# Twenty spare matmuls per quad on TensorE ahead of two waits, in a two-layer graph network

**Profile.** The page is one execution under the profiler, slowest core; times in us unless marked ns, Lnnn a source line. Parts: engine busy times, 40 slices in busy tenths (PEclk is TensorE's granted clock), DMA queues, the critical chain, the costliest instruction groups (busy, mean ns, idle before and its releaser), DMA issues. The chain is left out here.

```text
span 3140.3 us, 57474 instructions
## 1 busy us (share of the span) xinstructions
PE 2402.6 (77%) x19350; PEld 2036.1 (65%) x19350; DVE 1839.2 (59%) x6709; ACT 930.5 (30%) x1703; POOL 1584.3 (50%) x1632
## 2 busy tenths in 40 slices
PE   5567866877778678777776778877777877869997
PEld 5456655666666566566665666656666666369995
DVE  5566665666666666666666566666666667560004
ACT  2233323333332333333333333323333333430003
POOL 5455555555555555555555555555555553420001
PEclk8777677677676776776667776677677778789999
DMA  6344444344445434434443444443444443358882
GB/s 222 103 129 151 118 128 139 110 146 151 122 128 152 140 108 151 147 112 140 152 127 120 150 123 126 151 142 108 150 151 117 134 149 96 128 226 306 302 299 76
DMA packets 169700, 465.60 MB, mean 148 GB/s; under 512 B 98976, under 2 KB 113568, under 8 KB 147715
## 3 DMA queue, kind: packets, MB, share of 16 engines
q1 hardware_dynamic: 118578, 359.66, 34.3%
q0 software_dynamic: 50176, 102.86, 12.2%
q10 hardware_dynamic: 692, 0.04, 0.0%
HBM read 360.69 MB, written 101.70 MB: 147 GB/s over the span
## 5 line engine op out<-in xcount | busy, mean ns | idle before, releaser
L556 POOL DMA_INDIRECT gath<-P_d,src_i x1540 | 1460.7, 949 | 1099.9 <-DVE pre L628 495.8
L704 PE MATMUL ps_cnt<-edgeK,edgeL 128*128 128x250 bf16 (+1 forms) x3136 | 659.4, 377 | 432.2 <-ACT counts L763 240.8
L690 PE MATMUL ps_pre<-wc,eT 128*128 128x128 f32 x3136 | 800.2, 380 | 84.0 <-issue 54.9
L690 PEld LDWEIGHTS ps_pre<-wc,eT 128*128 128x128 f32 x3136 | 656.3, 257 | 147.6 <-issue 100.3
L704 PEld LDWEIGHTS ps_cnt<-edgeK,edgeL 128*128 128x128 bf16 x3136 | 353.5, 122 | 583.3 <-issue 341.7
L618 DVE TENSOR_SCALAR edgeK<-iotaK,key 128x500 bf16<-128x500 f16 (+1 forms) x1568 | 667.4, 485 | 0.0
L628 DVE TENSOR_TENSOR pre<-ps_pre,gath 128x512 f32<-128x512 f32 x392 | 267.9, 684 | 666.4 <-remote 584.7
L763 ACT ACTIVATE counts<-ps_cnt 128x1000 bf16<-128x1000 f32 x392 | 406.1, 1036 | 757.0 <-remote 583.5
L723 PE MATMUL ps_sum<-edgeN,h 128*128 128x40 f32 x3136 | 508.6, 316 | 65.6 <-issue 33.5
L723 PEld LDWEIGHTS ps_sum<-edgeN,h 128*128 128x128 f32 x3136 | 478.0, 230 | 98.3 <-ACT h L779 43.7
L691 PE MATMUL ps_pre<-Qw,nodeE 96*128 96x128 bf16 x1568 | 405.8, 259 | 25.7 <-issue 24.9
(11 more groups left out here) (139 smaller groups left out, 1234.2 us busy)
## 6 DMA issues: line engine op xcount, KB each, us to landing
eT<-eT SPq DMA_DIRECT2D x56, 1792.0 KB
A_d<-counts SPq DMA_DIRECT2D x56, 1568.0 KB
A_c<-A_d SPq DMA_DIRECT2D x56, 1568.0 KB, 8.0
rel_b<-rel_d SPq DMA_DIRECT2D x56, 672.0 KB
gath<-P_d,src_i POOLq DMA_INDIRECT x1568
Qw<-Q_d SPq DMA_DIRECT2D x392, 24.0 KB
Q_d<-Qst SPq DMA_DIRECT2D x7, 672.0 KB, 5.8
xT_sb<-xT SPq DMA_DIRECT2D x7, 448.0 KB, 7.5
```

The lines of the kernel that those rows point to most:

```text
L556: pool.indirect_dma_start(gath[:, q, t * D:(t + 1) * D], None, v["P_d"], bass.IndirectOffsetOnAxis(ap=src_i[k][:, c:c + 1], axis=0)).then_ ...
L690: T.matmul(o, eT[k][:, e0:e0 + P], wc[:], start=True, stop=False)
L704: last = T.matmul(o[:, :, w0:w0 + w], edgeL[x][:, j, 0:P], r, start=(j == 0), stop=(j == QT - 1 and q == 0), skip_group_check=True)
```

**Old kernel.**

| what | value |
|---|---|
| time, median of 3 runs (lowest to highest) | 3133.72 us (3115.71 to 3149.87) |
| profiled execution, its own time | 3142.04 us |
| profiled execution, span | 3140.3 us |
| mean granted clock of PE (1 is full speed) | 0.753 |
| PE busy | 2402.6 us (77%) |
| DVE busy | 1839.2 us (59%) |
| POOL busy | 1584.3 us (50%) |
| ACT busy | 930.5 us (30%) |

**Task.**

```python
# layer 0
m_in = jnp.concatenate([h_node[src], h_node[dst], h_edge], axis=-1)
m = silu(m_in @ msg_W1 + msg_b1) @ msg_W2 + msg_b2
agg = segment_sum(m, dst)
h_new = silu(concatenate([h_node, agg]) @ upd_W1 + upd_b1) @ upd_W2 + upd_b2
x = layernorm(x + layernorm(h_node + h_new, ln_gamma, ln_beta))
# layer 1
agg = segment_sum(x[src], dst) / maximum(deg, 1)
h = relu(relu(concatenate([x, agg]) @ W1 + b1) @ W2 + b2)
x = layernorm(x + h)
```

**Patch.** PE gets a helper that issues ten bf16 matmuls (128x128 stationary, 128 columns) into a PSUM bank of their own that nobody reads. It is called twice in each quad: between the products and the sums, and between the sums and the count.

```diff
+SPARE = 10
...
+    ps_spare = ctx.enter_context(nc.psum_tensor("ps_spare", [P, 512], F32))
...
+        def keep_busy():
+
+            for _ in range(SPARE):
+                T.matmul(ps_spare[:, 0:P], identb[:], onesb[:], start=True, stop=True)
+
         def group(half, k, first=False, last=False, second=False):
             g = 2 * half + k
             for q in range(GQ):
...
                     products(s + 1, 0, k1, half1)
+                keep_busy()
                 sums(s, q, k, g, first)
+                keep_busy()
                 if q < GQ - 1:
                     count(s + 1, q + 1, k, g)
```

**Effect.** The kernel now needs 9.2% more time.

| | before | after |
|---|---|---|
| time, median (lowest to highest) | 3132.12 us (3115.71 to 3155.85), 10 runs | 3420.64 us (3398.47 to 3437.19), 10 runs |
| profiled span | 3140.3 us | 3415.8 us |
| mean granted clock of PE | 0.753 | 0.828 |
| one quad, from DVE's add to the next add (L628, after L630), mean from 220 to 2600 us | 6.62 us | 7.32 us |

The kernel became slower: ratio 1.0916, 95% interval [1.0877, 1.0956], or 288.5 us. The 0.70 us more per quad times 392 quads is 274 us, so the loss lies in the edge stage.

The account below looks back on a forecast made before the run. It took the 2560 us edge stage as partly slowed by PE's clock falling in waits, beside gathers PE can't hasten. A 150 us clock gain less some 80 us delay, net about 70 us, gave 3060 us, 8 in 10 between 2880 and 3270.

Parts of the forecast that it names:

- PE's waits taken as idle room: Edge stage: 430 to 860 us of spare PE work against 620 us idle; hidden where PE truly waits.
- the delay: Edge stage: where PE doesn't truly wait, spare matmuls delay h's sums and the counts; some 80 us given back.
- remote, often a gather, which a faster PE can't hasten: Edge stage: DVE waits for something the trace calls remote, often one of POOL's gathers (1461 us in all).
- the clock: Edge stage: spare matmuls raise PE's clock only in part; perhaps 100 of 392 quads gain 1.5 us (150 us).
- the strongest way to the other side: Edge stage: clock unmoved, spare work 1.6 us per quad, PE's 2570 us fills the stage: about 3270 us; slower 0.36.

**Why the prediction was wrong.**

**The result.** The prediction was 3060 us, a small gain, with 43% for faster; the kernel took 3420.64 us, 9.2% more, outside the range of 2880 to 3270 us.

**The main cause.** While POOL issues a row of gathers, one right behind the other, PE gets through only some 110 instructions (weight loads and matmuls together; medians of 107 to 116 in four kernels). Then it starts one to three matmuls per 0.7 us, and word of its results reaches ACT and DVE late, in the changed kernel mostly until 1 to 2.5 us after the last gather of the row. In the kernel before, 110 instructions are more than one and a half quads of PE's work (70 each). The change adds 40 instructions per quad, so they are one quad, and PE stalls earlier in the row (5.2 us after its start, in the median, against 8.8 us). The gaps that the profile ends with "issue" grew from 246 to 533 us, and a quad took 7.32 instead of 6.62 us.

With the gathers left out of both kernels the gaps went, the time fell to 2212.84 and 2337.99 us, and the change cost 125 us instead of 288 us. These 125 us are PE's own time for the matmuls: there PE is busy 343 us longer with them (2226.0 against 1883.4 us), and 216 us of that fall into time in which it had been idle. The two parts need not add up exactly: without gathers the clock is already at 0.954, so that there the change could win little back.

**The step that failed: PE's waits taken as idle room.** The prediction set 430 to 860 us of spare work against 620 us of idle PE time, said that work is hidden where PE truly waits, and priced the delay at some 80 us. The change lost 288 us even after a higher clock had shortened the other matmuls by 232 us, so by this estimate the spare work cost some 520 us. The waits were not free room. A large part of them was PE's own stall, seen through others: PE waited for ACT's copy, ACT for the semaphore of a count that had long ended by the records, and that often came only after POOL's row of gathers. Two lines of the kernel before show it: the count that ACT copies at 1517.13 us had ended at 1511.55 us.

```profile
1511.34 0.21 PE L710 MATMUL ps_cnt<-carry,identb 128*128 128x25 bf16 x2
...
1517.13 1.17 ACT L763 ACTIVATE counts<-ps_cnt 128x1000 f32 x1 [5.96 <-remote]
```

Forty more instructions per quad do not fill such a wait; they use up what PE gets through before it. That the number of instructions counts was shown directly. The same columns in 6 matmuls instead of 20 per quad cost 74 us. The same number of matmuls, 20 per quad, with one column each cost 317 us, more than the change.

**A second step: "remote, often a gather, which a faster PE can't hasten".** DVE's waits of this kind were read as waits for the gathers. The trace of the kernel before shows that they were not: the last gather of a quad was issued at least 26.8 us before the add that uses it (median 40 us), and no gather took longer than 8.7 us from its issue to its last packet (counted in the packets' order). Of the 200 adds that DVE waited over 1 us for, 169 read products that had ended over 1 us before by the records, and 168 of these began within 0.12 us of the late semaphore update of the products: the waits were mostly for word of PE's results. Crowded transfers are out too: with the bulk transfers left out, and the traffic down to some 40 GB/s, the kernel before took 3218.72 us, 1.2% more than with them (3177.61 us). The cue was in the rows: ACT's copy of the counts, which waits for no gather at all, ended its own "remote" wait at 1517.13 us (above), and DVE's add at 1517.17 us.

**What was right: the clock.** It rose from 0.753 to 0.828, and the matmuls that both kernels have became shorter. The matmuls of the count, the two product matmuls and the f32 sums together went from 2374 us of busy time to 2142 us (659.4 + 800.2 + 405.8 + 508.6 against 580.2 + 696.9 + 369.7 + 494.9), 232 us less. The prediction had estimated a gain of 150 us from the clock. It was the other term, the delay, that decided.

**What the strongest way to the other side said.** It had the spare work take 1.6 us per quad with the clock unmoved, so that PE's total fills the stage and a third to a half of that work shows: about 3270 us. Its sum does not come out: 1.6 us for 392 quads is 627 us, and a third to a half of that is 210 to 310 us, so 3340 to 3450 us. The measured time lies in there, but for another reason in part: the clock moved, PE's busy time rose by 354 us (2402.6 to 2757.0 us), and the gaps on "issue" grew by 287 us, while the waits for ACT and DVE went away.

**The pages beside it.** The Trainium skill, "TensorE: Matmul & The Clock Gate", section "Wait — 56ns, not 53.3ns?", gives 55.6 ns from start to start for warm matmuls of 128 columns; the trace of the changed kernel without gathers agrees, with 0.56 us from the first of ten to the matmul behind them. The Trainium skill, "SBUF — State Buffer", section "Who interferes with whom", says that "DMA never contends with a compute engine." Here DMAs issued from POOL did hold up PE: with the gathers left out the gaps went, and the kernel before took 30% less time. Whether the page's SBUF ports have a part in that, no run here shows.

**Open.** What it is in a row of gathers that stops PE (POOL's own instructions, the descriptors it makes, or the packets) was not separated, nor where the 110 instructions come from. That PE waits for its program is unlikely: the packets that bring it take as long with the gathers as without them (median 0.98 us in the kernel before, 1.02 us without its gathers), and the changed kernel without gathers received as many (180) and had no gaps. Whether gathers delay the start of a packet, the trace does not tell.

The recording is a rival that no run tested. The traces with gathers lack some semaphore updates (of the 392 of the products the kernel before shows 341, and all without gathers), and every time here is that of an execution recorded with its span and clock. So whether writing the records takes part in the stall is not known.

Not all of the 30% need be PE's stall either. POOL starts back-to-back gathers 1.25 us apart, so 5.0 us for the four of a quad, and without gathers a quad took 4.21 us: of the 2.41 us per quad that went, some 0.8 us could by this estimate be the gathers' own rate.

**What to carry to other kernels.**

Before PE is given spare work to keep its clock up, find out why it is idle. If its results reach the others microseconds after the recorded end of its matmuls, and the waits end shortly after a row of indirect DMAs on POOL, suspect that PE is stalled and not idle; here the added instructions then made it worse. If spare matmuls are tried at all, use few wide ones (74 us lost instead of 288 us here), and look at the gathers first: without them this kernel took 30% less time.

**What the runs showed of the hardware.**

- Rows of indirect DMAs on POOL stalled PE. PE issued a median of 107 to 116 instructions from the start of the row to its first gap in four kernels with 70 to 110 instructions per quad. All 121 stretches of gaps in the changed kernel began inside a row, and 96% ended 1 to 2.5 us after it. Without the gathers no gap on "issue" was left (246 and 533 us with them).
- In such a stretch PE's semaphores come late: the sums that ended at 1508.70 us by the records were announced at 1515.49 us. The profile then names the wait of the other engine "remote" or "issue", and not PE. Of 392 copies of the counts, 169 began over 2 us after the recorded end of their matmuls in the kernel before, and none without gathers.
- The low clock went with the gathers: without them the granted clock of the kernel before rose from 0.753 to 0.954 with no spare work at all. That it was low because PE stalled fits this, but was not shown apart from the gathers.
- Nearly all bulk traffic of the edge stage could go (148 to 73 GB/s over the span) without any gain in time.
